# SyncE order, operand turns, placing of the maxima, padding and row normalisation rearranged in fused attention

## The diff under test

`STEADY`: both turns of the even pair are taken in rounds 5 and 7 of turn 0, and the second v projection goes to round 1 of turn 1. SyncE: the q operand of the even pair is placed at the end of turn 0 instead of ahead of the maxima in turn 1, and the k operand of the odd pair in turn 3 instead of turn 2. The maxima are laid out so that two transfers place them instead of four (the layout of `parts` follows). The padding of `records` is written in four pieces at G = 4, 8, 12 and 16 instead of in one at G = 0. From batch 2 on GpSimd instead of VectorE normalises the rows. The rounding of a weight chunk moves from round 2 to round 4.

```diff
-    parts = sb("parts", [P, GH, 2, QT])
+    parts = sb("parts", [P, 2, 2, 2, QT])
...
+    FILLED_AT = (4, 8, 12, 16)
...
-    STEADY = {(0, 1): ("v", 4, 0), (0, 5): ("v", 4, 1), (0, 7): ("turn", 4, 0), (1, 1): ("turn", 3, 1), (1, 5): ("xt", 7, 0),
+    STEADY = {(0, 1): ("v", 4, 0), (0, 5): ("turn", 4, 0), (0, 7): ("turn", 4, 1), (1, 1): ("v", 3, 1), (1, 5): ("xt", 7, 0),
...
         def place_maxima(G):
             sp.wait_ge(mt_done, G + 1)
-            for p in range(2):
-                for a in range(2):
-                    i = 2 * p + a
-                    sp.dma_start(q_st[G // 2 % 3][64 * a + 48:64 * a + 50, G % 2 * 2 + p, :].bitcast(F32),
-                                 max_rows[2 * QT * i:2 * QT * (i + 1), :].bitcast(F32)).then_inc(max_placed[G % 2], 16)
+            for a in range(2):
+                sp.dma_start(q_st[G // 2 % 3][64 * a + 48:64 * a + 50, G % 2 * 2:G % 2 * 2 + 2, :].bitcast(F32),
+                             max_rows[4 * QT * a:4 * QT * (a + 1), :].bitcast(F32)).then_inc(max_placed[G % 2], 16)
...
         for G in range(-1, NGT):
             turn, b = G % NG, (G + NG) // NG
-            if turn == 1 and 1 <= b < B:
+            later = 1 <= b < B
+            if turn == 1 and later:
                 store(2 * b, 1)
-                place(sp, 2 * b, 0)
-            if turn == 2 and 1 <= b < B:
+            if turn == 2 and later:
                 store(2 * b + 1, 0)
             if 0 <= G + 1 < NGT:
                 place_maxima(G + 1)
...
-            if turn == 1 and 1 <= b < B:
+            if turn == 1 and later:
                 place(sp, 2 * b, 1)
+            if turn == 3 and later:
+                place(sp, 2 * b + 1, 1)
+            if turn == 0 and later:
+                store(2 * b, 0)
             if chunk_at(G - 1) is not None:
                 store_chunk(chunk_at(G - 1))
             if chunk_at(G) is not None:
                 load_chunk(chunk_at(G))
-            if turn == 2 and 1 <= b < B:
+            if G in FILLED_AT:
+                n = E // len(FILLED_AT)
+                at = E * REGION + FILLED_AT.index(G) * n * P
+                sp.dma_start(rows_in[at:at + n * P, :].rearrange("(s p) d -> p s d", p=P),
+                             pad[:, :].unsqueeze(1).broadcast_to([P, n, ROW])).then_inc(filled, 16)
+            if turn == 0 and later:
+                place(sp, 2 * b, 0)
+            if turn == 2 and later:
                 store(2 * b + 1, 1)
                 place(sp, 2 * b + 1, 0)
-                place(sp, 2 * b + 1, 1)
-            if turn == 0 and 1 <= b < B:
-                store(2 * b, 0)
...
-            if G == 0:
-                sp.dma_start(rows_in[E * REGION:, :].rearrange("(s p) d -> p s d", p=P), pad[:, :].unsqueeze(1).broadcast_to([P, E, ROW])).then_inc(filled, 16)
-        sp.wait_ge(filled, 16)
+        sp.wait_ge(filled, 16 * len(FILLED_AT))
...
+        def norm_apply(b):
+            pool.wait_ge(rstd_done, b + 1)
+            pool.wait_ge(qk_done, b * QT)
+            pool.wait_ge(xt_ps, b * DC)
+            for t in range(QT):
+                nc.gpsimd.tensor_scalar(xn[:, t, :], X[:, b * QT + t, :], meanvar[:, t, 0:1], rstd[:, t:t + 1],
+                                        ALU.subtract, ALU.mult).then_inc(xn_done, 1)
...
             if chunk_at(G - 1) is not None:
                 chunk_rest(chunk_at(G - 1))
+            if norm_at(G) is not None:
+                norm_apply(norm_at(G))
...
-            if r == 2 and chunk_at(G - 1) is not None:
+            if r == 4 and chunk_at(G - 1) is not None:
...
-            if norm_at(G) is not None and r == 7:
-                for t in range(QT):
-                    norm_apply(norm_at(G), t)
```

More of the change, by code:

```diff
@@ L324, in max_split @@
         def max_split(Gn):
-            maxima = negmax[Gn % 2][:, :, :]
-            part = lambda c: parts[:, :, c, :].rearrange("p i t -> p t i")
+            of_pairs = lambda x: x[:, :, :].rearrange("p t (r a) -> p t r a", a=2)
+            maxima = of_pairs(negmax[Gn % 2])
+            part = lambda c: parts[:, :, c, :, :].rearrange("p a r t -> p t r a")
             pool.wait_ge(max_done, Gn * 8 + 8)
@@ L330, in max_split @@
                 pool.wait_ge(mt_ps, Gn)
-            nc.gpsimd.tensor_copy(part_r[:, :, :], maxima).then_inc(nm_hi, 1)
+            nc.gpsimd.tensor_copy(of_pairs(part_r), maxima).then_inc(nm_hi, 1)
             pool.wait_ge(nm_hi, Gn + 1)
-            nc.gpsimd.tensor_copy(part(0), part_r[:, :, :].bitcast(F32)).then_inc(nm_done, 1)
-            nc.gpsimd.tensor_tensor(part(1), maxima, part_r[:, :, :].bitcast(F32), ALU.subtract).then_inc(nm_done, 1)
+            nc.gpsimd.tensor_copy(part(0), of_pairs(part_r).bitcast(F32)).then_inc(nm_done, 1)
+            nc.gpsimd.tensor_tensor(part(1), maxima, of_pairs(part_r).bitcast(F32), ALU.subtract).then_inc(nm_done, 1)
         def chunk_rest(c):
@@ L402, in misc_job @@
                 if Gm > 0:
-                    act.wait_ge(max_placed[(Gm - 1) % 2], 64 * ((Gm - 1) // 2 + 1))
+                    act.wait_ge(max_placed[(Gm - 1) % 2], 32 * ((Gm - 1) // 2 + 1))
                 nc.scalar.copy(max_rows[:, :], misc[0:GH * 2 * QT, 0:P]).then_inc(mt_done, 1)
@@ L449, in norm_aggregate @@
             dve.wait_ge(stats_done, b * QT + QT)
+            if b > 2:
+                dve.wait_ge(xn_done, b * QT)
             dve.sem_inc(held, 1)
@@ L625, in misc_job @@
                 pe.wait_ge(nm_done, Gm * 2 + 2)
-                nc.tensor.transpose(misc[0:GH * 2 * QT, 0:P], parts[:, :, :, :].rearrange("p i c t -> p (i c t)"),
+                nc.tensor.transpose(misc[0:GH * 2 * QT, 0:P], parts[:, :, :, :, :].rearrange("p a c r t -> p (a c r t)"),
                                     ident[:, :]).then_inc(mt_ps, 1)
@@ L649, in scores @@
             if kt == 0 and a == 0:
-                pe.wait_ge(max_placed[G % 2], 64 * (G // 2 + 1))
+                pe.wait_ge(max_placed[G % 2], 32 * (G // 2 + 1))
             if R == DOUBLE + 1:
```

## The program it belongs to

```python
x = L0_attn_x                                     # (8, 512, 256) f32, 16 heads of 16
def _L0_attn_ref(x, w_qkv, w_out, b_out):         # x: the layer-normed rows
    qkv = x @ w_qkv
    q, k, v = jnp.split(qkv, 3, axis=-1)
    ...
    q = q * cos + rotate_half(q) * sin
    k = k * cos + rotate_half(k) * sin
    dots = jnp.einsum('bhid,bhjd->bhij', q, k) * scale
    attn = jax.nn.softmax(dots, axis=-1)
    out = jnp.einsum('bhij,bhjd->bhid', attn, v)
    ...
    return out @ w_out + b_out
x = x + _layernorm(_L0_attn_ref(_layernorm(x, axis=-1), ...), axis=-1)
x = x + _layernorm(_L0_ffn_ref(_layernorm(x, axis=-1), ...), axis=-1)
```

## Baseline

| what | value |
| --- | --- |
| time, median of three runs | 906.98 us (899.35 to 912.85) |
| span of the profiled execution | 941.9 us |
| TensorE matmul busy | 789.9 us (84%) |
| VectorE busy | 652.5 us (69%) |
| ScalarE busy | 519.9 us (55%) |
| GpSimd busy | 370.8 us (39%) |
| TensorE busy in 125 to 175 us | 46.54 of 50 us |
| VectorE busy in 125 to 175 us | 44.44 of 50 us |
| TensorE granted clock, 125 to 175 us | 1.00 |

### One profiled run, no edit

The page is one execution under the profiler, slowest core; times in us unless marked ns, Lnnn a source line. Parts: engine busy times, 40 slices in busy tenths (PEclk is TensorE's granted clock), DMA queues, the critical chain, the costliest instruction groups (busy, mean ns, idle before and its releaser), DMA issues. The chain is left out here.

```text
span 941.9 us, 14973 instructions
## 1 busy us (share of the span) xinstructions
PE 789.9 (84%) x4690; PEld 491.1 (52%) x4690; DVE 652.5 (69%) x1256; ACT 519.9 (55%) x1047; POOL 370.8 (39%) x442
## 2 busy tenths in 40 slices
PE   4688998999989989899688779899978877778884
PEld 3433343443434434334233358777757777777773
DVE  4488689797887988967679457777644444443785
ACT  1226577776777767767567633344324554545363
POOL 4430171631715417144100104566650555556342
PEclk9869799998999999989989989999999888988997
DMA  7856528737578275672664013453545344445994
GB/s 153 236 119 179 123 62 203 158 105 168 91 179 177 92 178 96 151 175 88 151 113 181 1 48 108 141 179 120 169 157 176 113 143 131 134 140 184 268 180 90
DMA packets 112421, 133.29 MB, mean 142 GB/s; under 512 B 16724, under 2 KB 80726, under 8 KB 112344
## 3 DMA queue, kind: packets, MB, share of 16 engines
q1 hardware_dynamic: 98616, 108.39, 45.9%
q0 software_dynamic: 13248, 23.15, 9.4%
q10 hardware_dynamic: 480, 0.79, 0.5%
HBM read 68.18 MB, written 59.87 MB: 136 GB/s over the span
## 5 line engine op out<-in xcount | busy, mean ns | idle before, releaser
L480 DVE TENSOR_REDUCE negmax<-ring 128x2 f32<-128x1024 f32 x256 | 307.0, 1212 | 85.1 <-PE ring L643 84.0
L430 ACT ACTIVATE probs<-scores 128x512 f32<-128x512 f32 x498 | 273.6, 599 | 110.8 <-PE scores L661 107.7
L661 PE MATMUL scores<-q_st,k_st 64*128 64x512 f32 x498 | 207.5, 475 | 30.2 <-ACT probs L430 15.1
L643 PE MATMUL ring<-k_st,q_st 48*128 48x512 f32 x512 | 185.6, 480 | 22.5 <-DMA k_st<-rows_in 7.2
L661 PEld LDWEIGHTS scores<-q_st,k_st 64*128 64x128 f32 x498 | 83.7, 192 | 178.3 <-ACT probs L430 108.4
L675 PE MATMUL av<-probs,v_aug 128*32 128x512 f32 x1024 | 142.5, 630 | 6.3 <-ACT probs L430 6.3
L331 POOL CAST part_r<-negmax 128x16 fp32r<-128x16 f32 x32 | 7.6, 237 | 210.0 <-DVE negmax L480 210.0
L643 PEld LDWEIGHTS ring<-k_st,q_st 48*128 48x128 f32 x512 | 72.6, 198 | 33.3 <-issue 20.4
L1534 POOL DMA_INDIRECT rows_out<-m_y,projected x48 | 47.3, 985 | 66.0 <-ACT m_y L1599 53.2
L166 POOL TENSOR_TENSOR scratch<-qk_raw,cos 128x512 f32<-128x512 f32 x29 | 37.1, 1278 | 79.5 <-ACT qk_raw L383 78.4
L1685 DVE TENSOR_TENSOR m_h_lo<-scores,m_h_hi 128x512 fp32r<-128x512 f32 x40 | 27.7, 692 | 53.7 <-ACT m_h_hi L1585 42.9
(11 more groups left out here) (253 smaller groups left out, 1672.2 us busy)
## 6 DMA issues: line engine op xcount, KB each, us to landing
q_st<-rows_in SPq DMA_DIRECT2D x96, 128.0 KB, 4.6
k_st<-rows_in SPq DMA_DIRECT2D x90, 128.0 KB, 5.5
experts<-split SPq DMA_DIRECT2D x8, 1024.0 KB
projected<-records SPq DMA_DIRECT2D x48, 129.0 KB
split<-O SPq DMA_DIRECT2D x24, 256.0 KB, 2.8
experts<-rows_out SPq DMA_DIRECT2D x10, 512.0 KB, 9.8
m_rows<-records SPq DMA_DIRECT2D x32, 129.0 KB, 2.1
X<-in_x SPq DMA_DIRECT2D x8, 512.0 KB, 5.0
```

Of the source, the lines that this page charges most:

```text
L430: nc.scalar.activation(probs[r // 2 % 2][r % 2][:, a, :], score_of(R)[:, a, :], ACT.Exp, scale=HD ** -0.5).then_inc(exp_done, 1)
L480: nc.vector.tensor_reduce(negmax[Gn % 2][:, t, 2 * p:2 * p + 2], ring[t % 2][:, :, :], AX.X, ALU.max, negate=True).then_inc(max_done, 1)
L643: last = nc.tensor.matmul(half[:, a, :], q[rows, t * P:(t + 1) * P], k[rows, :], start=True, stop=True)
L661: nc.tensor.matmul(score_of(R)[:, a, :], k[rows, kt * P:(kt + 1) * P], q[rows, :], start=True, stop=True).then_inc(sc_ps, 1)
```

## A guess before measuring

The prediction took TensorE to set the attention's pace, with pauses set by SyncE's order. Four savings summed to 19.5 us, counted at 70% as 14 us, giving 893 us, with 80% between 884 and 905 us.

## On the chip

Run time went down by 1.3%.

The changed kernel took a median of 893.78 us (five runs, 892.68 to 899.08) beside 908.27 us for the kernel before (five runs). The ratio is 0.9868, with a 95% interval of 0.9825 to 0.9911. Run once more on another chip it took 891.94 us beside 907.74 us, a ratio of 0.9808 (0.9751 to 0.9865).

What follows compares the result with a forecast made beforehand.

Steps and rivals of the forecast that it cites:

- 70% of a sum of four savings: Whole attention: 70% of 19.5 us counted, 14 us, because a delay removed lets the next limit (exponentials, VectorE's queue) show.
- 10.5 us of waits for the maxima: Turn 1: maxima issued first, by two transfers, land some 3 to 4 us earlier; nearly all of 10.5 us goes.
- 7 us from an earlier k operand: Before natural scores: pauses sum to 10.3 us; both turns and the q placing moved into turn 0 return 7 us.
- 1 us in the opening: Before 100 us: the missing large padding and fewer issues may give 1 us.
- 1 us of normalising: VectorE: losing 6.9 us of normalisation shortens one 1.6 us burst per batch that can delay maxima; 1 us.
- The feared delay of the maxima's split: Start of turn 1: GpSimd's rows delay the split, odd pair's k lands late; 2 us in six batches, gains halved, about 910 us.

## Review

### Why the prediction was right, and where it was not

The forecast was 893 us and the measured median 893.78 us (0.9868 of before, 0.9825 to 0.9911). The direction was right, and so was the main step, that TensorE's waits for the maxima would go. That the number fits is in good part luck. The forecast was 70% of a sum of four savings: 10.5 us of waits for the maxima, 7 us from an earlier k operand, 1 us in the opening and 1 us of normalising. The first came as pauses gone, the second did not come at all, the third was some nine times as large, and the fourth was too small to measure. The second and the third nearly cancelled. No run tests the 70%.

- **The main cause is that TensorE no longer waits for the maxima, above all once, at G = 2.** Of PE's idle time before 560 us, 14.1 us were waits for them, and none is left; the last issue of the maxima moved from 5.2 to 1.7 us after their copy. The wait of 5.23 us at G = 2, with the half clock behind it, was worth 9.5 us (8.7 us in a second execution), most of the 11.2 us (14.1 us) by which the attention became shorter in the trace. The other 8.9 us of pauses went too. But 6.1 us of them lay in the 23 groups from G = 2 to G = 25, and these took 344.9 and 340.7 us in two executions, where they had taken 343.0 us: late k operands took it back. With k no longer late they take 323.8 us.
- **Issuing the maxima first is not enough by itself.** The forecast gave as the reason that they are issued ahead of q and by two transfers. With this swap alone made in the old kernel, the time rose to 931.7 us (ratio 1.0247): q and k then landed late and 36.4 us of pauses came up before the natural scores. With four transfers instead of two in the changed kernel it stayed at 893.8 us. With the padding, the chunk's rounding or the normalising put back, one at a time, the gain stayed as well. What is left, by elimination, is that q's turning and placing go ahead of the maxima, into turn 0; that the odd pair's k is placed a turn later was never put back either, so this is argued and not shown.
- **The opening was sized at 1 us and gave 8.7 to 9.5 us.** I summed waits from 100 us on, and the largest, 5.23 us at 95.94 us, lay just ahead. It came up beside a 2 MB padding transfer, and TensorE ran at half clock for some 8 us behind it. With the padding alone cut in pieces in the old kernel the wait fell to 1.3 us and the group from 22.09 to 17.09 us; with all of the change it takes 12.62 us. This term was mis-sized.
- **The 7 us from an earlier k operand did not come.** This is the step that failed by its mechanism. Those pauses were 6.8 us of PE's idle time before and 8.5 us after. I took it that turning k earlier makes it land earlier. SyncE still stored k behind the six transfers of q and behind a piece of padding, and began to place it 4.5 us after the maxima's copy instead of 5.3 us. With k's store put ahead of q the pauses vanished and the kernel took 874.9 us (ratio 0.9677). So the changed kernel left 12 to 17 us lying by the ratios, about as much as it won.
- **Cutting the padding in pieces gave nothing in this order, and probably cost something.** With one piece again the changed kernel took 886.1 us (0.9796, 0.9764 to 0.9828, against 0.9868 and 0.9808), although the group at G = 2 went back to 21.03 us, for the 23 groups behind it took only 327.9 us. In four batches pauses of at most 1.0 us are 1.5 to 3.1 us long with the pieces, with half clock behind six of the eight in two executions. With k stored first the pieces do no such harm.
- **Moving the normalising to GpSimd gave nothing that can be measured.** I counted 1 us for it. GpSimd takes 1224 ns for what VectorE does in 406 ns. On one chip, in the kernel with k first and one weight chunk rounded later, VectorE normalising took 876.5 us and GpSimd 874.3 us, within the intervals. In the changed kernel itself the VectorE form measured 888.6 us, which leaves open whether GpSimd costs a few us there.
- **The feared delay of the maxima's split came, for another reason.** TensorE waits six times 1.04 us for it. It is the weight chunk, rounded two rounds later, that makes GpSimd late: with round 2 restored the waits vanish, and with VectorE normalising they stay. The time stayed at 891.5 us (0.9869), as turn 1 takes 0.6 us more then and the pauses before the natural scores remain. The k operand of the odd pair, placed a turn later, was not late: all five of PE's pauses before natural scores are in turn 2, before the even pair.

Two more things were not isolated: the earlier turns from the earlier placing, and the w_out transfers as the cause of the 5 us by which G = 26 is longer than the groups behind it. The 3 us between the 11.2 us and the 14.5 us of the medians are within what single executions differ by; in the second execution the attention was 14.1 us shorter.

### What to carry to other kernels

When one queue issues everything in order, cost a reordering by when the last operand of each consumer lands, and check what stands ahead of the store that the next load waits for. Issuing the maxima ahead of q cost 2.5% in the old kernel here, and storing k ahead of q won 1.3 to 1.9% in the changed one. Sum waits over the whole phase, and not from a convenient starting point: the largest single pause stood just outside the window that was read.

### What the runs showed of the hardware

A pause of TensorE costs far more when the granted clock falls behind it, and its length alone did not tell here whether it does. In the changed kernel a pause of 1.80 us at 272.8 us was followed by 0.50 until past 286 us, and the two groups there took 33.98 us, 6.9 us more than in the kernel with k stored first, which has no pause there. In a second execution of the same kernel the pause at that place was 1.75 us long, the clock stayed at 1.00, and the two groups took 28.80 us, 1.7 us more than in that kernel. Two batches later a pause of only 1.34 us was followed by 0.51 from 388 to 394 us. The kernel before kept 1.00 behind a pause of 1.64 us. With the padding whole, pauses of at most 1.0 us in the later batches left the clock at 1.00. What decides in between was not found.

A single tensor with two per-row scalars, 128x256 f32, took 1224 ns on GpSimd and 406 ns on VectorE, 3.0 times as long. The Trainium skill ("GPSIMD Engine Reference", section "4.1 Engine selection") gives GpSimd as about 2 times slower than VectorE for elementwise work on two inputs, and as roughly at line rate for one. For this one-input form the trace does not agree with it, and the measurement decides.
